# Expert up products in two row halves and four banks, query rows written by ScalarE, in a five-part language-model tower

**Profiler page.** The page is one execution under the profiler, slowest core; times in us unless marked ns, Lnnn a source line. Parts: engine busy times, 40 slices in busy tenths (PEclk is TensorE's granted clock), DMA queues, the critical chain, the costliest instruction groups (busy, mean ns, idle before and its releaser), DMA issues.

```text
span 761.1 us, 12107 instructions
## 1 busy us (share of the span) xinstructions
PE 622.1 (82%) x4561; PEld 478.7 (63%) x4561; DVE 455.0 (60%) x1127; ACT 283.7 (37%) x488; POOL 364.8 (48%) x426
## 2 busy tenths in 40 slices
PE   6889999989977457686878777458997798888996
PEld 3657777775555347575767676433776587773666
DVE  3634444256667568898899889945433746654423
ACT  0173535438956421110000000046532537666430
POOL 1695333127048757897788886133443300000334
PEclk7599999989999958989999999769997769999999
DMA  7000000000024420000000000000000000000000
GB/s 236 0 1 1 2 1 1 1 0 1 1 35 79 69 65 1 1 1 0 2 1 0 1 1 1 0 1 0 1 1 1 1 1 2 1 2 0 8 8 15
DMA packets 9691, 10.35 MB, mean 14 GB/s; under 512 B 5793, under 2 KB 8545, under 8 KB 9377
## 3 DMA queue, kind: packets, MB, share of 16 engines
q1 hardware_dynamic: 6416, 7.12, 3.5%
q0 software_dynamic: 2496, 2.04, 1.8%
q10 hardware_dynamic: 720, 0.41, 0.3%
HBM read 5.70 MB, written 0.52 MB: 8 GB/s over the span
## 4 chain that ended last, share of the span: by engine, by line
PE 54%; DVE 18%; POOL 11%; issue 6%; ACT 6%; DMA 4%; SPq 0%; DVEq 0%; ACTq 0%; POOLq 0%
PE bank L1043 8%; PE bank L1293 7%; PE bank L1031 7%; POOL features L496 7%; PE bank L1309 4%; PE bank L1311 4%; DVE features L1722 4%; PE bank L1120 3%; DVE bank L1756 3%; DVE features L1745 3%; PE bank L1369 2%; PE bank L1080 2%; PE bank L1089 2%; DMA coefs<-G 2%; DMA coefs<-sx 2%
## 5 line engine op out<-in xcount | busy, mean ns | idle before, releaser
L1120 PE MATMUL bank<-ident,features 128*128 128x128 f32 x920 | 129.6, 301 | 65.7 <-DVE features L1722 45.1
L1120 PEld LDWEIGHTS bank<-ident,features 128*128 128x128 f32 x920 | 116.6, 157 | 75.6 <-DVE features L1722 53.3
L496 POOL TENSOR_TENSOR features<-UV,coefs 128x1024 f32<-128x1024 f32 (+1 forms) x64 | 117.6, 1861 | 31.2 <-PE bank L1120 18.0
L1722 DVE TENSOR_TENSOR features<-UV,bank 128x1024 f32<-128x1024 f32 (+3 forms) x64 | 66.2, 1066 | 0.9
L1031 PE MATMUL bank<-xs,weights 128*128 128x512 f32 x128 | 59.5, 609 | 3.0 <-ACT xs L669 3.0
L678 ACT ACTIVATE G<-bank,cols 128x512 f32<-128x512 f32 x64 | 43.3, 686 | 49.6 <-PE bank L1031 49.4
L1043 PE MATMUL bank<-weights,G 128*128 128x128 f32 x512 | 59.8, 275 | 0.0
L1043 PEld LDWEIGHTS bank<-weights,G 128*128 128x128 f32 x512 | 58.4, 192 | 0.0
L344 POOL TENSOR_SCALAR rstd<-mv 128x4 f32<-128x4 f32 x8 | 1.9, 239 | 112.4 <-DVE mv L356 112.4
L745 ACT ACTIVATE hsT<-bank 128x256 f32<-128x256 f32 x16 | 6.1, 384 | 99.8 <-PE bank L1120 99.8
L471 POOL TENSOR_TENSOR UV<-xs,rows 128x512 f32<-128x512 f32 x16 | 20.4, 1273 | 46.7 <-DVE xs L1626 46.6
(11 more groups left out here) (308 smaller groups left out, 1353.5 us busy)
## 6 DMA issues: line engine op xcount, KB each, us to landing
weights<-in_w SPq DMA_DIRECT2D x2, 1024.0 KB, 11.3
weights<-in_ew SPq DMA_DIRECT2D x4, 256.0 KB, 3.9
features<-in_tok SPq DMA_DIRECT2D x1, 768.0 KB, 5.6
coefs<-G POOLq DMA_DIRECT2D x20, 25.5 KB, 4.9
coefs<-xs POOLq DMA_DIRECT2D x20, 25.5 KB, 5.2
coefs<-weights POOLq DMA_DIRECT2D x20, 25.5 KB, 5.3
coefs<-sx POOLq DMA_DIRECT2D x18, 25.5 KB, 5.0
rows<-in_rows SPq DMA_DIRECT2D x1, 384.0 KB, 6.9
```

The costliest lines, as they stand in the source:

```text
L496: pool.tensor_tensor(out, u, co, ALU.mult).then_inc(s["held_p"], 1)
L1120: last = mm(out[:, P * k:P * k + P], x[:, P * k:P * k + P], ident[:], is_transpose=True, start=first and k == 0, stop=last_ and k == n - 1 ...
L1722: dve.tensor_tensor(out, u, co.unsqueeze(3).broadcast_to([P, R, NH, DH]), ALU.mult)\
```

**Timings so far.**

- time, median of 3: 763.1 us (758.36 to 764.08)
- the profiled execution: 762.84 us, its span 761.1 us
- busy: PE, PEld, DVE, ACT, POOL: 622.1, 478.7, 455.0, 283.7, 364.8 us
- mean granted TensorE clock: 0.895
- recurrent part, 300 to 480 us: PE 134.94, DVE 158.59, ACT 15.85, POOL 147.21 us busy; clock 0.92
- first experts, 520 to 560 us: PE 39.29, DVE 19.29, ACT 20.48, POOL 19.43 us busy; clock 0.97
- second experts, 720 to 761 us: PE 34.02, DVE 12.17, ACT 9.35, POOL 14.54 us busy; clock 0.96

**Task.**

```python
h = tok(x)                                  # four MLP layers, head; out 16 x 128 x 64
h = h + fast_rnn(layernorm(h))              # 16 steps, state per head
h = h + moe0(layernorm(h))                  # 8 experts, 64 -> 128 -> 64, one routing for all rows
h = h + attention(layernorm(h))             # 8 heads of 8
h = h + moe1(h)                             # 8 experts, routed by token
...
def experts(x, W1, b1, W2, b2):             # W1: (8, 64, 128), W2: (8, 128, 64)
    for e in range(8):
        g = gelu(x @ W1[e] + b1[e])
        y += (g @ W2[e] + b2[e]) * w[..., e]
...
def ff_step(W, qt, kt, vt, bt):             # fast_rnn, then a second one of the same kind
    W = W + (bt * (vt - W @ kt))[:, None] * kt[None, :]
    z = W @ qt                              # here: sum over earlier steps r of (k_r . q_t) u_r
```

**Modification.**

- The up weights of even experts lie on partitions 0 to 63 and those of odd experts on 64 to 127. The input is turned onto both halves: four transposes give partitions 0 to 63, four further products with the identity give 64 to 127. Each up product reads 64 rows of one half; the zero padding is gone.
- The up products go through four banks, even and odd experts in different ones; each waits for the gelu of the one four before it. Some other uses move to other banks for that. In the second experts two of the down tiles come before the bias product.
- `wk` reads the upper half in the attention's projections, whose input is turned in the same way.
- In the recurrent part the query coefficients are scaled once for all steps, in `sums` on VectorE; `query_row` becomes a ScalarE copy, a step ahead; GpSimd's scaling in `queries` goes. `bankER` has one buffer and `bankCR` lies in bank 3.
- Between the first experts and attention some norms (`d`) and `add_experts` stand in another order.

```diff
...
         w2f = WA[:, NL * 4 * DT:2 * NL * 4 * DT]
-        ew1 = [w1f[:, 1024 * k:1024 * k + 1024].rearrange("p (e f) -> p e f", e=E) for k in range(2)]
+        ew1 = [w1f[:, 512 * k:512 * k + 512].rearrange("p (e f) -> p e f", e=E // 2) for k in range(2)]
         ew2 = [w2f[:, 512 * k:512 * k + 512].rearrange("p (e d) -> p e d", e=E) for k in range(2)]
-        wq, wk = (w2f[0:D, 1408 + P * k:1408 + P * k + P] for k in range(2))
+        wq, wk = (w2f[D * k:D * k + D, 1408:1408 + P] for k in range(2))
         wv, wproj = (w2f[:, 1152 + D * k:1152 + D * k + D] for k in range(2))
...
         bankCQ = bank[2][:, 0:256].rearrange("p (k r h) -> p k r h", k=2, r=T)
-        bankCR = bank[2][:, 256:384].rearrange("p (r h) -> p r h", r=T)
-        bankER = bank[3][:].rearrange("p (k n) -> p k n", k=2)
+        bankCR = bank[3][:, 256:384].rearrange("p (r h) -> p r h", r=T)
+        bankER = bank[3][:, 0:HB]
...
         def turn_bank(k, c):
-            return bank[c % 2 if k == 0 or c >= 2 else 2 + c]
+            return bank[6 if k == 0 else 2 + c if c < 2 else c % 2]
+
+        def expert_bank(k, c, e):
+
+            low, high = ((2, 0), (3, 1)) if k == 0 or c >= 2 else ((2, 4), (3, 5)) if c == 0 else ((2, 1), (3, 7))
+            return bank[(high if e % 2 else low)[e // 2 % 2]]
...
             for k in range(2):
-                for t, n in ((ew1[k][0:D], "ew1"), (ew2[k][:], "ew2"), (eb2[k][:], "eb2")):
+                for h in range(2):
+                    sp.dma_start(ew1[k][D * h:D * h + D], a[f"ew1_{k}"][:, h::2, :]).then_inc(s["load_experts"], 16)
+                for t, n in ((ew2[k][:], "ew2"), (eb2[k][:], "eb2")):
                     sp.dma_start(t, a[f"{n}_{k}"]).then_inc(s["load_experts"], 16)
+            sp.wait_ge(s["load_rows"], 48)
+            lo, hi = COL["gamma1"][0], COL["beta1"][1]
+            sp.dma_start(cols[D:P, lo:hi], a["cols"][0:D, lo:hi]).then_inc(s["load_experts"], 16)
             for t, n in ((wq[:, 0:D], "wq"), (wq[:, D:P], "wq"), (wk[:, 0:D], "wk"), (wk[:, D:P], "wk"),
...
             def queries(t):
                 part = queries_of(t)
-                if part:
-                    cq = C[:, t, 2 * NH:KD * NH, 0:t + 1]
-                    pool.wait_ge(s["query_row"], t + 1)
-                    ch(pool.tensor_tensor(cq, cq, rsum[:, t, 2, :].unsqueeze(2).broadcast_to([P, NH, t + 1]), ALU.mult))
-                    ch.settle()
                 for i, r0, r1_ in part:
...
             def second_norm(c):
-                rstd_pool(pool, ch, ("d", c), CH)
                 r = slice(CH * c, CH * c + CH)
...
                 rstd_pool(pool, ch, ("f1", c), CH)
+                if c:
+                    rstd_pool(pool, ch, ("d", c - 1), CH)
...
+            def query_row(t):
+
+                act.wait_ge(s["sums_done"], 1 if t < CH else 2)
+                if t:
+                    act.wait_ge(s["read_p"], reads_of("fast", t - 1)[-1][0] + 1)
+                act.activation(bankCQ[:, t % 2, 0:t + 1, :], C[:, t, 2 * NH:KD * NH, 0:t + 1].rearrange("p h r -> p r h"),
+                               ACT.Copy).then_inc(s["query_row"], 1)
+
             def exponentials(t):
                 act.wait_ge(s["e_sub"], t)
-                act.activation(bankER[:, t % 2, :], dd[:, t % 2, :], ACT.Exp).then_inc(s["h_exp"], 1)
+                act.activation(bankER, dd[:, t % 2, :], ACT.Exp).then_inc(s["h_exp"], 1)
...
             zeros = ones[D:P, 0:1]
-            act.activation(w2f[D:P, 1152:1280], zeros.broadcast_to([D, 128]), ACT.Copy, scale=0.0)
-            act.activation(xa[D:P].rearrange("p k n -> p (k n)"), zeros.broadcast_to([D, 1024]), ACT.Copy, scale=0.0)
-            act.activation(w1f[D:P, 0:2048], zeros.broadcast_to([D, 2048]), ACT.Copy, scale=0.0).then_inc(s["pad"], 1)
+            act.activation(w2f[D:P, 1152:1280], zeros.broadcast_to([D, 128]), ACT.Copy, scale=0.0).then_inc(s["pad"], 1)
+            query_row(0)
             held_out(1)
...
                     exponentials(t)
+                if t + 1 < T:
+                    query_row(t + 1)
                 if t and t + 1 < T:
...
                 if k == 0 and c >= 2:
-                    act.wait_ge(s["x_up"], E * (c - 1))
-                dst, src = xin(k, c)[0:D], turn_bank(k, c)[0:D, :]
+                    act.wait_ge(s["x_up0"], E // 2 * (c - 1))
+                    act.wait_ge(s["x_up1"], E // 2 * (c - 1))
+                dst, src = xin(k, c), turn_bank(k, c)[:]
                 if k == 0:
...
                 else:
-                    act.activation(dst, src, ACT.Identity, bias=col("beta1", parts=D),
-                                   scale=col("gamma1", parts=D)).then_inc(s["x_xT"], 1)
+                    act.activation(dst, src, ACT.Identity, bias=col("beta1"), scale=col("gamma1")).then_inc(s["x_xT"], 1)
             def expert_gelus(k, c, e0=0, e1_=E):
...
                 for e in range(e0, e1_):
-                    act.wait_ge(s["x_up"], E * x + e + 1)
+                    act.wait_ge(s[f"x_up{e % 2}"], (E * x + e) // 2 + 1)
                     if e == 0 and x >= 2:
                         act.wait_ge(s["x_down"], CH * (x - 1))
-                    act.activation(G2[x % 2][:, e, :], bank[2 + e % 2][:], ACT.Gelu,
+                    act.activation(G2[x % 2][:, e, :], expert_bank(k, c, e)[:], ACT.Gelu,
                                    bias=col(f"eb1{k}", e)).then_inc(s["x_gelu"], 1)
...
                 for j in range(CH):
-                    last = tr(turn_bank(k, c)[0:D, P * j:P * j + P], src[:, CH * c + j, :], ident[:])
+                    tr(turn_bank(k, c)[0:D, P * j:P * j + P], src[:, CH * c + j, :], ident[:])
+                for j in range(CH):
+                    last = mm(turn_bank(k, c)[D:P, P * j:P * j + P], src[:, CH * c + j, :], ident[:], start=True, stop=True)
                 last.then_inc(s["x_T"], 1)
...
                     i = E * x + e
-                    if i >= 2:
-                        pe.wait_ge(s["x_gelu"], i - 1)
-                    mm(bank[2 + e % 2][:], ew1[k][:, e, :], xin(k, c),
-                       start=True, stop=True).then_inc(s["x_up"], 1)
+                    if i >= 4:
+                        pe.wait_ge(s["x_gelu"], i - 3)
+                    if k == 1 and c == 1 and e == 2:
+                        pe.wait_ge(s["pos_saved"], NC)
+                        pe.wait_ge(s["comb_done"], NC)
+                    r = slice(D * (e % 2), D * (e % 2) + D)
+                    mm(expert_bank(k, c, e)[:], ew1[k][r, e // 2, :], xin(k, c)[r],
+                       start=True, stop=True).then_inc(s[f"x_up{e % 2}"], 1)
...
                 for j in range(CH):
-                    last = tr(bank[0][0:D, P * j:P * j + P], XN[:, CH * c + j, :], ident[:])
+                    tr(bank[0][0:D, P * j:P * j + P], XN[:, CH * c + j, :], ident[:])
+                for j in range(CH):
+                    last = mm(bank[0][D:P, P * j:P * j + P], XN[:, CH * c + j, :], ident[:], start=True, stop=True)
                 last.then_inc(s["d_T"], 1)
...
                 mm(bank[1][:], wq, xa[0:D, 0, :], start=True, stop=True).then_inc(s["d_q"], 1)
-                mm(bank[0][:], wk, xa[0:D, 0, :], start=True, stop=True).then_inc(s["d_k"], 1)
+                mm(bank[0][:], wk, xa[D:P, 0, :], start=True, stop=True).then_inc(s["d_k"], 1)
...
             def second_bias(h):
                 pe.wait_ge(s["wT_ready"], 2 + h)
+                pe.wait_ge(s["x_gelu"], E * (NC + 2))
                 if h:
...
             turn_weights(0)
+            expert_down(1, 0, 0, 2)
             second_bias(0)
-            expert_down(1, 0)
+            expert_down(1, 0, 2, CH)
             pe.wait_ge(s["e_norm"], 4)
...
                 ch(dve.tensor_tensor(bsum[:, r], beta[:, r], rsum[:, r, 0:2, :], ALU.mult))
+                cq = C[:, r, 2 * NH:KD * NH, 0:T]
+                ch(dve.tensor_tensor(cq, cq, rsum[:, r, 2, :].unsqueeze(3).broadcast_to([P, t1 - t0, NH, T]), ALU.mult))
                 ch.settle()
                 dve.tensor_tensor(bsum2[:, r], bsum[:, r], rsum[:, r, 0:2, :], ALU.mult).then_inc(s["sums_done"], 1)
-
-            def query_row(t):
-
-                dve.tensor_tensor(bankCQ[:, t % 2, 0:t + 1, :], C[:, t, 2 * NH:KD * NH, 0:t + 1].rearrange("p h r -> p r h"),
-                                  rsum[:, t, 2, :].unsqueeze(1).broadcast_to([P, t + 1, NH]),
-                                  ALU.mult).then_inc(s["query_row"], 1)
-                dve.wait_ge(s["query_row"], t + 1)
...
                 dve.wait_ge(s["upd_done"], t + 1)
-                query_row(t)
+                dve.wait_ge(s["query_row"], t + 1)
                 part = reads_of("fast", t)
...
             for c in range(NC - 1):
-                add_experts(c)
+                add_experts(chunk[c])
                 f1_stats(c)
...
                 f1_apply(c)
+                if c == NC - 2:
+                    add_experts(chunk[NC - 1][0:2])
                 if c:
...
                     positional_softmax()
```

(33 more changed lines are left out.)

**After the run.** Faster: a run takes 2.8% less time than it did.

The changed kernel takes 740.94 us (median of 4 runs, 739.86 to 743.97), the kernel before it 763.59 us (4 runs, 758.36 to 765.33). The ratio is 0.9721, with a 95% interval of 0.9665 to 0.9776: faster. The profiled execution of after took 740.56 us, its span is 738.7 us.

The account below looks back on a forecast made before the run. It took TensorE's queue to bound both expert parts, and VectorE's step, directly or through TensorE and GpSimd, the recurrent part. Gains of 4.8, 6.5, 7.5 and 1 us, about 20, took 763.1 to 743 us, range 733 to 754.

Parts of the forecast that it names:

- Up products: Both expert parts: with two row halves at once, gelus limit a chunk's eight products, 4.8 us, 2.8 us less than before.
- The four products added to each turn: Turn of the expert input: two passes of 0.11 us each add 0.9 us to the transposes' 0.60 us.
- First experts: First expert part: three chunks at 2.8 us less four turns at 0.9 us, a gain of 4.8 us.
- Second experts: Second expert part: 11 us for four chunks, less 3.6 for turns and about 1 for table loads and router, 6.5 us.
- Recurrent part: About eight late steps: query row off VectorE and 0.37 us of GpSimd, some 10 us less 2.5 for early scaling, 7.5.
- The reordered norms before attention: Between first experts and attention: the new order of norms was put at a gain of 1 us.
- The danger it named: Expert parts: TensorE waits for gelus, clock falls, products double in parts, about 772 us; slower by over 1% given 0.03.

**Why the prediction was right in the time and only in part in the cause.**

The prediction said 743 us, from 763, and 740.94 was measured. The main cause that it named, for 11.3 of its 20 us, was that even and odd experts' up products, on two row halves, run two at a time. Net of their turns, that is not what made the kernel faster. A kernel with everything of the change except those halves (128-row products with zero padding, the input turned once) took 742.99 us against 766.17 before, ratio 0.9685; the full change has 0.9721, and the intervals overlap. The intervals leave the halves a net effect between about 5 us gained and 11 us lost. The added turn products (four for each chunk, which bring its input to the upper half) cost about 7 us (742.99 to 749.96 us when they alone were put back), and running the products on two halves then gave back about 9 us (to 740.94); each of the two steps is uncertain by 5 to 8 us. **What made the kernel faster is the recurrent part with the query row moved off VectorE and its scaling off GpSimd (9.6 us when done alone, 752.88 against 762.48), and, for the rest, four banks for the up products together with the new order of the work around the experts and attention (without the halves, 23.2 us less than before in all, 742.99 against 766.17).** The last two were run only together, and so were the parts of the first; how they share was not separated.

- **Up products, predicted 2.8 us less for a chunk.** Right where it acts: eight take 4.76 us in place of 7.59, and the gelus now limit them, 4.74 us without a gap. The sum for it, 4.8 us, came out partly by luck: its four gelus of 0.69 us took 0.59, and the first product with its wait 1.16 us (519.62 to 520.78) in place of 0.9. The Trainium skill, "TensorEngine Tiling (Array Packing)", section "PSUM Bottleneck", says that after tiling the emptying of PSUM may become the limit; the trace agrees with those two numbers. But the comparison was made with the kernel before, not with four banks and no halves: there the eight take 7.03 us, and only 2.3 us are the halves' own.
- **The four products added to each turn, which bring the input to the upper half, predicted 0.9 us a turn.** At full clock they took 1.09 us; in the router's stretch, at the lower clock, 1.97 us. That stretch grew by 2.4 us, of which 1.4 are there in the kernel with the recurrent part alone too (27.1 to 28.5 us), so they are not the turns'. The price of a turn at the lower clock was missing in the sum. First experts and router together came out 3.4 us shorter, where 4.8 had been forecast.
- **Second experts, predicted 6.5 us.** Measured 12.3 us (80.6 to 68.3). This is the mis-sized step. The prediction took TensorE to run almost without a gap in both expert parts, from a row of the first. In the second it was busy 17.40 of 20 us from 680 us on and 17.80 of the next 20: with two banks each product waited for a gelu, and for the table loads of ScalarE before it. With no halves at all the part is already 72.9 us, 7.7 less. Part of that can be the clock's, 0.91 from 680 to 700 us before and 1.00 in the kernel without halves. Rows of the kernel before, timeline, show waits that with four banks and the new order are gone or shorter:

```profile
697.42 1.98 PE L1293 MATMUL bank<-UV,weights 128*128 128x512 f32 x4 [1.74 <-ACT G L840]
...
715.03 1.96 PE L1293 MATMUL bank<-UV,weights 128*128 128x512 f32 x4
...
718.29 5.79 PE L1293 MATMUL bank<-UV,weights 128*128 128x512 f32 x12 [1.30 <-ACT features L840]
```

  The eight products of the second chunk shown took 9.05 us (715.03 to 724.08). In the kernel without the halves they take 7.11:

```profile
696.82 7.11 PE L1313 MATMUL bank<-UV,weights 128*128 128x512 f32 x16
```

- **Recurrent part, predicted 7.5 us net of the scaling put in front.** Right in direction and near in size: 9.6 us (ratio 0.9888, 0.9814 to 0.9963) when done alone, 7.2 us in the profile of the full change. Its price for one query row, 1.25 us, came from a single row; the sixteen of the kernel before took 11.6 us in all. The scaling put in front took 2.3 us of the chain (0.61 and 1.68), 2.5 had been forecast. That VectorE's product was the limit was not shown apart from GpSimd's: in the kernel with this part alone, GpSimd's share of the chain that ended last fell from 11% to 4%.
- **The reordered norms before attention, predicted 1 us.** In the full change's profile attention did not get shorter (117.9 to 118.2 us), though its first scores start 12.0 us (559.5 to 571.5) after the last full set of down products in place of 16.1 us (569.9 to 586.0). The 4 us were lost again later in attention, at a granted clock of 0.73. The kernel without the halves kept them: 113.2 us. So did a kernel with the halves and two products in flight, at 113.7 us, so the halves as such do not explain the loss; its cause stays open.
- **The danger it named, that TensorE waits for gelus and the clock falls to its lower level, about 772 us.** The changed kernel was spared in its expert parts but for a moment (0.52 from 674 to 677 us; mean 0.91, 0.895 before). With the row halves kept, but each product waiting for the gelu two before, it came: TensorE waited up to 2.06 us for gelus, the clock was 0.50 from 520 to 554 us and from 730 to 740 us, and the kernel took 783.82 us. Whether the waits alone lowered the clock there is not shown, and waits are not the only way to it. With all up products on one row half and nothing else changed, the clock stayed near 0.54 through the second experts while TensorE was busy 89.1 of 90 us, and the kernel took 790.62 us. With the same products padded to 128 rows it was 1.00 and the time 749.96 us.

The total was right in part by luck, as errors of opposite sign met. The prediction gave 11.3 us to the halves after their turns, for which no net gain could be measured, and nothing of its own to four banks, which with the new order brought 7.7 us in the second experts alone.

**What to carry to other kernels.**

Before crediting a packed product with a gain, price the kernel with the buffers it brings and without the packing: here deeper buffering and a small op moved off the engine that sets the pace gave the time, and the packing paid mostly for its own input. When two products share the array, give them enough banks that the next pair need not wait for the reader of the last one: with two in flight eight took 7.40 us, with four 4.76. Be wary of replacing a zero-padded product by one of half the rows that runs alone: read the granted clock, not only the busy time.

**What the runs showed of the hardware.**

- The granted clock differed between two kernels whose up products differ only in the rows they read. With equal count and order of products, and equal length at full clock (7.13 and 7.03 us for eight), 64-row ones one at a time had it at 0.52 to 0.55 from 670 to 760 us with TensorE busy 89.1 of 90 us (1.2 GHz for nearly all of it), 128-row ones with zeros in the upper weights had 1.00 from 660 to 740 us: 790.62 against 749.96 us. In the first experts the 64-row products ran at full clock too. In the second they began a chunk at 1.00 (728 to 731 us) and had 0.50 from 732 to 741 us, with no gap in TensorE's work. What makes the difference between the two places was not isolated. The Trainium skill, "TensorE: Matmul & The Clock Gate", Part 1, says that the gate goes by how busy TensorE has lately been and opens when it is busy. By that rule the busy 64-row stretch would have been at full clock; the measurement, 9.00 of 9.00 us busy at 0.50, differs and decides.
- 64-row products in pairs, one on each half, did run at 1.00 in the second experts (windows 680 to 720 us of the changed kernel, four products in flight). With two in flight and TensorE waiting for gelus between the pairs, they ran at 0.50 from 520 to 554 us.
- Gelus that follow each other without a wait took 0.59 us each (4.74 for eight), those that waited each for its product 0.69 us.
